# Second mixer's context by head pair, query transposes after its first outputs, tile 0's queries in three parts, values by four slots

**Profile.** One profiled execution on the slowest core, in us unless ns is written; L12 is line 12 of the kernel. 1 busy time (PEld: TensorE's weight loads), 2 busy tenths in 40 slices (PEclk: granted clock), 3 DMA queues, 4 the chain that ended last, 5 costly groups with the idle time before them and its releaser, 6 DMA issues.

```text
span 1894.0 us, 28044 instructions
## 1 busy us (share of the span) xinstructions
PE 1675.4 (88%) x8475; PEld 918.8 (49%) x8475; DVE 1270.5 (67%) x3345; ACT 412.2 (22%) x992; POOL 928.5 (49%) x1130
## 2 busy tenths in 40 slices
PE   6999999998789995999997888989898888989867
PEld 4358777775344442444444443535344343434323
DVE  5469898895466114601235788887978888887854
ACT  2100000001210221100122333333343333333222
POOL 1037666664000451000001677777777777777774
PEclk9989999998789997999998899999999999999899
DMA  4000000002201676000003999999999999999996
GB/s 158 0 1 2 2 2 2 2 2 72 74 28 67 154 155 174 0 0 0 0 0 115 340 398 410 406 410 408 408 409 405 409 408 402 399 401 400 409 410 273
DMA packets 118876, 384.38 MB, mean 203 GB/s; under 512 B 14204, under 2 KB 19708, under 8 KB 118762
## 3 DMA queue, kind: packets, MB, share of 16 engines
q0 software_dynamic: 97536, 348.17, 48.3%
q1 hardware_dynamic: 21226, 34.70, 5.3%
HBM read 368.73 MB, written 14.09 MB: 202 GB/s over the span
## 4 chain that ended last, share of the span: by engine, by line
PE 55%; DVE 14%; DMA 11%; issue 5%; POOL 5%; ACT 2%; DVEq 1%; POOLq 0%; SPq 0%; ACTq 0%
PE PS L1857 13%; PE PS L1567 9%; DMA ARENA<-in_L_ffn_w_dram,WREG 7%; PE PS L1735 5%; PE PS L1544 4%; DVE ARENA L1351 3%; POOL ARENA L684 3%; PE PS L1674 2%; PE PS L1652 2%; PE PS L1826 2%; PE PS L1685 2%; PE PS L1619 2%; PE PS L1772 2%; PE PS L1723 2%; DMA XN<-in_L_ffn_w_dram,WREG 2%
## 5 line engine op out<-in xcount | busy, mean ns | idle before, releaser
L684 POOL DMA_INDIRECT ARENA<-in_L_ffn_w_dram,WREG x416 | 412.5, 992 | 425.8 <-DVE WREG L1325 290.4
L1857 PE MATMUL PS<-ARENA 128*128 128x512 f32 x832 | 395.5, 626 | 81.2 <-ACT ARENA L838 81.2
L838 ACT ACTIVATE ARENA<-ident,WREG 128x128 f32<-128x128 f32 x640 | 231.5, 396 | 522.5 <-DVE WREG L1360 323.2
L606 POOL TENSOR_TENSOR XNT<-WREG,wparts 128x128 bf16 x400 | 212.2, 552 | 219.6 <-issue 128.3
L1857 PEld LDWEIGHTS PS<-ARENA 128*128 128x128 f32 x832 | 162.1, 200 | 289.6 <-issue 169.0
L1567 PEld LDWEIGHTS PS<-XNT,WREG 128*128 128x128 bf16 x2800 | 165.9, 98 | 49.5 <-issue 44.3
L1567 PE MATMUL PS<-XNT,WREG 128*128 128x128 bf16 x2800 | 178.7, 220 | 2.7 <-POOL XNT L606 1.3
L1033 DVE TENSOR_SCALAR WREG<-iota,edgef,windows 128x1280 bf16<-128x1280 int16 x280 | 168.4, 661 | 10.4 <-PE PS L1567 10.4
L1351 DVE CUSTOM_DVE_ANT_0 ARENA<-wparts,ARENA 128x512 f32<-128x512 f32 x208 | 136.9, 691 | 47.1 <-DMA ARENA<-in_L_ffn_w_dram,WREG 46.9
L1351 DVE CUSTOM_DVE_ANT_0 ARENA<-edgef,ARENA 128x512 f32<-128x512 f32 x208 | 135.1, 690 | 33.9 <-DMA ARENA<-in_L_ffn_w_dram,WREG 33.7
L684 POOL DMA_INDIRECT XNT<-in_L_ffn_w_dram,WREG x112 | 109.3, 976 | 38.6 <-issue 31.3
(11 more groups left out here) (353 smaller groups left out, 2224.9 us busy)
## 6 DMA issues: line engine op xcount, KB each, us to landing
ARENA<-in_L_ffn_w_dram,WREG POOLq DMA_INDIRECT x416, 10.6
ARENA<-in_L_ffn_W_dram SPq DMA_DIRECT2D x12, 512.0 KB, 5.4
WREG<-in_L_mix_w_qkv_T_dram SPq DMA_DIRECT2D x1, 3072.0 KB, 9.9
X<-in_x_dram SPq DMA_DIRECT2D x2, 1280.0 KB, 7.6
norm_rows<-XN SPq DMA_DIRECT2D x10, 256.0 KB, 3.2
stream_rows<-X SPq DMA_DIRECT2D x10, 256.0 KB, 2.0
X<-stream_rows SPq DMA_DIRECT2D x10, 256.0 KB, 4.5
out_dram<-X SPq DMA_DIRECT2D x9, 256.0 KB
```

Of the source, the lines that this page charges most:

```text
L606: return pool.tensor_tensor(ohd[o].rearrange("p (q c) -> p q c", q=4), eq32[:, ds(b * WIN, WIN)].unsqueeze(1).to_broadcast([P, 4, WIN]), w ...
L684: pool.indirect_dma_start(slot[n % SLOTS], None, d["L1_ffn_w"], bass.IndirectOffsetOnAxis(ap=rowid[k][:, g:g + 1], axis=0)).then_inc(s_gat ...
L838: act.activation(diag[g % 4], ident[:, :], ACT.Copy, scale=vals[:, g:g + 1]).then_inc(s_dg, 1)
L1857: last = mm(bank(6 + k), diag[g % 4], slot[(t * GPT + g) % SLOTS][:, D:2 * D], start=g == 0, stop=g == GPT - 1)
```

**Old kernel.**

| what | value |
|---|---|
| time, median of 3 (lowest to highest) | 1901.09 us (1896.24 to 1901.55) |
| profiled execution, its own time | 1895.77 us |
| profiled execution, span | 1894.0 us |
| mean granted TensorE clock | 0.949 |
| PE busy | 1675.4 us, 88% |
| DVE busy | 1270.5 us, 67% |
| ACT busy | 412.2 us, 22% |
| POOL busy | 928.5 us, 49% |
| q0 (the gathers among others) | 97536 packets, 348.17 MB, 48.3% of 16 engines' span |

**Task.**

```python
# mixer (8 heads of 64)
q = softmax(q, axis=-1) * scale
k = softmax(k, axis=-2)
context = einsum('bhnd,bhne->bhde', k, v)
out = einsum('bhde,bhnd->bhne', context, q)      # heads joined
out = einsum('bnh,dh->bnd', out, w_out)
out = gamma_layer_norm(out, gamma)
x = x + gnn + out
# product-key feed-forward on queries = layernorm(x)
q = (x @ Wq + bq).reshape(-1, 8, 128)            # 8 heads
s1t, i1 = top_k(s1, 8); s2t, i2 = top_k(s2, 8)   # 256 keys per half
scores, best = top_k(all pairs s1t + s2t, 8)
indices = take_along_axis(all_idx, best)         # of 65536 rows
inner = einsum('bd,bhkd->bhk', x, w_down[indices])
vals = relu(inner) * softmax(scores)
out = einsum('bhk,bhkd->bd', vals, w_up[indices])
x = x + out
```

**Patch.** The context is computed and masked for each head pair by itself, in the banks 6, 7, 2 and 5, and the output-matrix products are interleaved with it. Of the query transposes, tiles 0 and 1 stay ahead of the context and tile 2 comes before the mixer outputs; tiles 3 to 6 come behind the mixer outputs of tiles 0 and 1, and tiles 7 to 9 behind the scores of tile 0's first two heads. Tile 0's head queries come in three parts of two, four and two heads. The values of a head are formed four slots at a time; the last head of the last tile still has them one by one. The signals that hand the score banks and the slots to the last stage are given at two places instead of one.

```diff
@@ -55,6 +55,7 @@
 TK = 8
 GPT = PH * TK
 AHEAD = 2
+HALF = TK // 2
 SLOTS = 23
 EPS = 1e-5
 CONSTANTS = 18
@@ -426,6 +427,8 @@
         s_dg = sem("diagonal_ready")
         s_xo = sem("tile_output_added")
         s_st = sem("tile_stored")
+        QUERY_PARTS = [[(0, range(0, 2)), (1, range(2, 6)), (0, range(6, 8))]]
+        QUERY_PARTS += [[(0, range(0, 4)), (1, range(4, 8))] for t in range(1, T)]
         QUERIES_AFTER = [range(2 * j + 2, 2 * j + 4) for j in range(KD)]
         HIDDEN = [(f, c) for f in range(FB) for c in CHUNKS]
         norm_rows = nc.dram_tensor("norm_rows", [NP, D], F32).ap()
@@ -799,16 +802,19 @@
                 act.wait_ge(s_gx, i + 1)
                 act.activation(GT[:, D * i:D * i + D], bank(2 + i), ACT.Copy).then_inc(s_gxc, 1)
             qT3 = qT1.rearrange("p (j n) -> p j n", j=KD)
-            with act.Fori(0, T // 2) as pair:
-                for k in range(2):
-                    act.wait_ge(s_qt, pair * 2 + (k + 1))
-                    act.activation(qT3[:, :, ds((pair * 2 + k) * P, P)],
-                                   bank(k).rearrange("p (j c) -> p j c", j=KD), ACT.Copy).then_inc(s_qtc, 1)
-            def head_queries(t, half):
-
-                act.wait_ge(s_q4, t * 2 + (half + 1))
-                for h in range(4 * half, 4 * half + 4):
-                    act.activation(qT4[:, P * h:P * h + P], bank(half, P, start=P * (h % 4)), ACT.Identity,
+            def query_transpose_copy(t):
+                act.wait_ge(s_qt, t + 1)
+                act.activation(qT3[:, :, P * t:P * t + P], bank(t % 2).rearrange("p (j c) -> p j c", j=KD),
+                               ACT.Copy).then_inc(s_qtc, 1)
+
+            for t in range(3):
+                query_transpose_copy(t)
+
+            def head_queries(t, part):
+                b, heads = QUERY_PARTS[t][part]
+                act.wait_ge(s_q4, sum(map(len, QUERY_PARTS[:t])) + part + 1)
+                for h in heads:
+                    act.activation(qT4[:, P * h:P * h + P], bank(b, P, start=P * (h - heads[0])), ACT.Identity,
                                    bias=bq4[:, h:h + 1]).then_inc(s_q4c, 1)
 
             def score_exponentials(t, k):
@@ -829,11 +835,10 @@
                         head_queries(t + 2, 0)
                     if more and h == 7:
                         score_exponentials(t + 1, 1 - k)
-                    final = t == T - 1 and h == PH - 1
-                    act.wait_ge(s_vals, t * PH + (h + 1))
+                    part = 1 if t == T - 1 and h == PH - 1 else HALF
                     for g in range(TK * h, TK * h + TK):
-                        if final:
-                            act.wait_ge(s_vals, t * PH + (h + 1) + (g - TK * h))
+                        if g % part == 0:
+                            act.wait_ge(s_vals, (t * GPT + TK * h) // HALF + (g - TK * h) // part + 1)
                         act.wait_ge(s_slot, t * GPT + (g + 1 + SLOTS - 4))
                         act.activation(diag[g % 4], ident[:, :], ACT.Copy, scale=vals[:, g:g + 1]).then_inc(s_dg, 1)
                 if norm:
@@ -859,13 +864,19 @@
             mixer_output(0)
             mixer_deviation(0)
             mixer_output(1)
+            query_transpose_copy(3)
             stream_deviation(0)
+            for t in range(4, 7):
+                query_transpose_copy(t)
             norm_transpose(0, 0)
             mixer_deviation(1)
             stream_deviation(1)
             act.wait_ge(s_w4, 48)
             head_queries(0, 0)
+            for t in range(7, T):
+                query_transpose_copy(t)
             head_queries(0, 1)
+            head_queries(0, 2)
             norm_transpose(1, 1)
             head_queries(1, 0)
             head_queries(1, 1)
@@ -1245,12 +1256,21 @@
             v.wait_ge(s_k1e, KD + 1)
             link(v.reciprocal(ksum1, ksum1))
             v.wait_ge(s_masks, 4)
-            v.wait_ge(s_cx, 1)
-            v.tensor_tensor(ctxT.rearrange("p (j c) -> p j c", j=KD), bank(6).rearrange("p (j c) -> p j c", j=KD),
-                            bmask.unsqueeze(1).to_broadcast([P, KD, P]), ALU.mult).then_inc(s_cxc, 1)
-            for j in range(KD):
+            def mask_context(j):
+                v.wait_ge(s_cx, j + 1)
+                v.tensor_tensor(ctxT[:, P * j:P * j + P], bank((6, 7, 2, 5)[j], P), bmask, ALU.mult).then_inc(s_cxc, 1)
+
+            def scale_output_matrix(j):
                 v.wait_ge(s_m1, j + 1)
                 v.tensor_scalar(M1[:, D * j:D * j + D], bank(3 + j % 2), ksum1[:, j:j + 1], None, ALU.mult).then_inc(s_m1c, 1)
+
+            mask_context(0)
+            mask_context(1)
+            mask_context(2)
+            scale_output_matrix(0)
+            mask_context(3)
+            for j in range(1, KD):
+                scale_output_matrix(j)
 
             def mixer_variance(t):
                 v.wait_ge(s_moc, t + 1)
@@ -1351,14 +1371,11 @@
                         last = v.tensor_tensor_reduce(out=down, in0=xcur[k], in1=down, scale=1.0,
                                                       scalar=0.0, op0=ALU.mult, op1=ALU.add,
                                                       accum_out=inner[:, g:g + 1])
-                        if final:
+                        if (g + 1) % part == 0:
+                            lo, hi = g + 1 - part, g + 1
                             link(last)
-                            v.scalar_tensor_tensor(vals[:, g:g + 1], inner[:, g:g + 1], 0.0, soft[k][:, g:g + 1],
+                            v.scalar_tensor_tensor(vals[:, lo:hi], inner[:, lo:hi], 0.0, soft[k][:, lo:hi],
                                                    ALU.max, ALU.mult).then_inc(s_vals, 1)
-                    if not final:
-                        link(last)
-                        v.scalar_tensor_tensor(vals[:, TK * h:TK * h + TK], inner[:, TK * h:TK * h + TK], 0.0,
-                                               soft[k][:, TK * h:TK * h + TK], ALU.max, ALU.mult).then_inc(s_vals, 1)
                     if norm and h == 2:
                         mixer_variance(t + 2)
                     if norm and h == 3:
@@ -1780,30 +1797,34 @@
                     last = pe.transpose(bank(t % 2, P, start=P * j), QR[:, D * t + P * j:D * t + P * j + P], ident[:, :])
                 last.then_inc(s_qt, 1)
 
+            def context(j):
+                for i in range(KD):
+                    last = mm(bank((6, 7, 2, 5)[j], P), Wq3[:, i, 2 * D + P * j:2 * D + P * j + P],
+                              GT[:, D * i + P * j:D * i + P * j + P], start=i == 0, stop=i == KD - 1)
+                last.then_inc(s_cx, 1)
+
+            def output_matrix(j):
+                pe.wait_ge(s_cxc, j + 1)
+                if j >= 2:
+                    pe.wait_ge(s_m1c, j - 1)
+                mm(bank(3 + j % 2), ctxT[:, P * j:P * j + P], Wo1[:, D * j:D * j + D],
+                   start=True, stop=True).then_inc(s_m1, 1)
+
             pe.wait_ge(s_q1n, T)
             pe.wait_ge(s_q1s, T)
             for t in range(2):
                 query_transpose(t)
             pe.wait_ge(s_gxc, KD)
-            for j in range(KD):
-                for i in range(KD):
-                    last = mm(bank(6, P, start=P * j), Wq3[:, i, 2 * D + P * j:2 * D + P * j + P],
-                              GT[:, D * i + P * j:D * i + P * j + P], start=i == 0, stop=i == KD - 1)
-            last.then_inc(s_cx, 1)
-            for t in range(2, 4):
-                query_transpose(t)
-            pe.wait_ge(s_cxc, 1)
-            for j in range(KD):
-                if j >= 2:
-                    pe.wait_ge(s_m1c, j - 1)
-                mm(bank(3 + j % 2), ctxT[:, P * j:P * j + P], Wo1[:, D * j:D * j + D],
-                   start=True, stop=True).then_inc(s_m1, 1)
-            for t in range(4, T):
-                query_transpose(t)
-            pe.wait_ge(s_qtc, T)
+            context(0)
+            context(1)
+            context(2)
+            output_matrix(0)
+            context(3)
+            output_matrix(1)
+            output_matrix(2)
+            output_matrix(3)
+            query_transpose(2)
             pe.wait_ge(s_m1c, KD)
-            pe.sem_inc(s_scf, 2)
-            pe.sem_inc(s_slot, SLOTS)
 
             def mixer_output(t):
                 if t >= 2:
@@ -1819,11 +1840,13 @@
                     last = pe.transpose(bank(k, P, start=P * i), xnext[k][:, P * i:P * i + P], ident[:, :])
                 last.then_inc(s_xtp[3], 1)
 
-            def queries(t, half):
-
-                for h in range(4 * half, 4 * half + 4):
+            def queries(t, part):
+                b, heads = QUERY_PARTS[t][part]
+                if part == 2:
+                    pe.wait_ge(s_q4c, len(QUERY_PARTS[t][0][1]))
+                for h in heads:
                     for i in range(KD):
-                        last = mm(bank(half, P, start=P * (h % 4)), Wq4[:, 1024 * i + P * h:1024 * i + P * h + P],
```

(11 more changed lines are left out.)

**Predicted.** The prediction took the indirect gathers of 512 KB, at a full DMA (408 GB/s, 1.28 us each), as the bound. It summed 7 us before the stream and 3 us at its end to 10 of 1901.09: 1890.5 us, range 1884 to 1896.5.

**Effect.** New time over old: 0.995, so faster.

| | before | after |
|---|---|---|
| median of 10 runs each | 1897.21 us (1894.62 to 1901.55) | 1887.34 us (1884.89 to 1893.87) |
| ratio to before, 95% interval | | 0.995 (0.9939 to 0.9961) |
| profiled execution, its own time | 1895.77 us | 1886.17 us |
| profiled execution, span | 1894.0 us | 1884.1 us |

What follows compares the result with a forecast made beforehand.

Steps and rivals of the forecast that it cites:

- The start: From the query transposes to the first gather: 4.3 us less 1 us delay, plus 2.7 us; first gather 6 us earlier.
- The pause: At the twenty-first gather's wait for its slot: 4.6 us from earlier queries plus 2.5 us from four-slot values, about 7 us.
- The stream between: Gathers behind the twenty-first keep their rate under a full DMA; halving the values brings nothing per tile.
- back-pressure: Behind the twenty-first gather: later waits for slots come merely from a full DMA; no gain per tile.
- The strongest way to the other side: In every head: one more dependent DVE pair, 0.3 us eighty times, costs up to 24 us, 1910 us; slower 0.03.
- The end: At the drain: with head 6's first four slots done ahead, PE ends near 1887.4 instead of 1890.6, 3.2 us.

**Why the prediction was right, and where a step missed.**

The change made the kernel 9.9 us faster, 1897.21 to 1887.34 us (ratio 0.995, 0.9939 to 0.9961). The prediction was 10 us, and 1890.5 us because it started from a first median of 1901.09. The main cause: the stream of 640 gathers, which fills the last 850 us at nearly the same rate before and after, restarts earlier after its first 20 slots are full, and drains faster at the end. By the traces the restart is worth 8.6 us and the drain 2.9; 1.5 us are lost between. That the sum came out so near to 10 is in part luck: the restart gave 1.6 us more than was forecast, and the stream lost 1.5 us for which the forecast had no term. With the new order of the start alone the kernel took 0.9971 of the time before, with the values by four slots alone 0.9978, and with four-slot values in only two heads, the first of the first tile and the last but one of the last tile, 0.9951 (0.9934 to 0.9967), the whole gain as near as four runs tell.

**The start.** The step was that six fewer transposes, less 1 us of delay for the transposes moved behind, give 3.3 us, and half of the first queries' 5.48 us gives 2.7, so that the first gather starts 6 us earlier. It started 6.6 us earlier (1032.18 to 1025.57). The parts were sized low: the first mixer output moved by 5.4 us (1004.91 to 999.51) where 4.3 was set down, so that the first norm transpose moved by 4.3 us (1014.93 to 1010.60) and not 3.3, and two heads' queries took 2.02 us, not 2.74. The second of these goes with the clock: before, the queries ran in part at the lower level, in the changed kernel at the higher one. The windows of before, then of after (PE busy is first, the granted clock third from the end, where 0.50 is 1.2 GHz and 1.00 is 2.4 GHz):

```profile
1012.00:1014.00 2.00, 0.02 (x1) 0.00 (x0) 1.47 (x3) 0.80 (x2) 0.00 (x0) 1.00 0.00 0
...
1016.00:1018.00 2.00, 1.73 (x10) 1.73 (x10) 1.50 (x3) 0.40 (x2) 0.00 (x0) 0.67 0.02 4
1018.00:1020.00 2.00, 2.00 (x11) 2.00 (x11) 1.31 (x5) 0.29 (x1) 0.00 (x0) 0.50 0.00 0
```

```profile
1012.00:1014.00 2.00, 1.97 (x16) 1.86 (x16) 1.68 (x4) 0.07 (x1) 0.00 (x0) 1.00 0.00 0
...
1016.00:1018.00 2.00, 1.80 (x16) 1.21 (x12) 1.47 (x7) 0.60 (x2) 0.00 (x0) 1.00 0.06 12
1018.00:1020.00 2.00, 1.17 (x8) 0.96 (x9) 1.85 (x7) 1.08 (x2) 0.00 (x0) 1.00 0.00 0
```

Why the clock held is not shown. Before, PE stood idle from 1012 to 1014.9 ahead of the queries, and in the changed kernel transposes fill that gap; but with the same transposes in the gap and four heads in the first part the clock fell to 0.50 behind it all the same, and those four heads took 5.44 us, against 5.47 before.

It did not all arrive. The two-head queries end at 1014.05, but ACT copies them only at 1015.24, since its program has tile 1's deviation ahead of the copy and that waits for DVE until 1015.04: some 1.1 us.

**The pause.** POOL looks for slots once in four gathers, so after twenty of the 23 slots it stands until the first slot comes back through DVE, ACT and PE. The step was that the slots' first return moves by 4.6 us for the later heads and tile 1's queries, and by 2.5 us more for the values of four slots instead of eight: 7 us. It was 8.6. The values gave 2.4 to 2.5: with them put back to eight the twenty-first gather stood at 1058.24 instead of 1055.74. The term mis-sized is the other: the first product moved by 6.2 (1055.76 to 1049.59). Tile 1's queries, which stand ahead of it, began 5.7 us earlier, 0.3 of which arose ahead of the change, and took 0.6 us less. Timeline of PE before, then after:

```profile
1041.60 10.16 PE L1826 MATMUL PS<-XNT,WREG 128*128 128x128 f32 x64 [0.69 <-ACT XNT L856]
```

```profile
1035.89 9.59 PE L1849 MATMUL PS<-XNT,WREG 128*128 128x128 f32 x64 [0.69 <-ACT XNT L861]
```

That 0.6 us was not forecast and is luck as far as is known: with the values by four alone, in the old order, the same 64 products took 8.80 us. The mechanism of the pause was right.

**The stream between.** The step was that the gathers run against a full DMA, so that splitting the values of every head brings nothing there. The second half is right in its sum: in 77 of the 79 newly split heads it can be left out without a measurable loss. The first half is the step that failed. With half the bytes of each gather (one run, 1909.01 us, beside 1899.72 for the kernel before) the DMA share fell to 0.68, and the stream did not speed up; from the twenty-first gather to the last product it took 845.9 us instead of 822.4. What paces it is POOL, which needs 1.01 + 0.30 us a gather in the changed kernel, all of the 1.31 us that one takes there (664 us for 506 gathers). In that stretch, from 1144 to 1808 us, it waits for no slot; there is only the gap of 0.30 us that stands before every gather.

Before the change it did wait for slots in between, and the prediction called this back-pressure. Behind the twenty-first gather POOL's timeline has 13 idle times of 0.41 to 2.48 us, 8.0 us more in all than the usual gap, 12 of them at the gathers where it looks for slots. The two longest:

```profile
1076.43 1.19 POOL L684 DMA_INDIRECT ARENA<-in_L_ffn_w_dram,WREG  x1 [2.48 <-PE PS L1857]
...
1869.19 1.20 POOL L684 DMA_INDIRECT XNT<-in_L_ffn_w_dram,WREG  x1 [2.35 <-PE PS L1857]
```

The changed kernel has one, of 3.05 us, so 2.8 us more than the gap: earlier slots do take 5.2 us of waiting out of the stream. It is given back: the mean of a gather instruction from the twenty-first on rises from 0.990 to 1.006 us, 10.3 us over 620, while the last product comes 8.3 us after the last gather's start instead of 12.0. Sum: 10.3 - 5.2 - 3.6 = 1.5 us, the loss of the stream. The other traces go the same way: the mean was 0.990 us with the new order and values by eight, 1.011 with the old order and values by four, and 1.010 with values by four and tile 0's queries in two parts. Why the instructions grow is not shown. So splitting every head brings nothing in between, but not because the bytes bind. DMA and POOL are so close here (408 GB/s would be 1.28 us a gather) that the windows alone could not tell them apart.

The Trainium skill, page "DMA: Bandwidth & Descriptors", section on the anatomy of one DMA, gives the data part of such a transfer as bytes / 436 GB/s; an estimate from it for 512 KB is 1.20 us a gather. The trace's 404 to 408 GB/s lie below that rate; this leaves room for a limit other than the bytes and does not show one.

**The strongest way to the other side**, that the extra pair of DVE instructions a head lets DVE set the slots' return and costs up to 24 us, did not come. The stream was 822.4, 824.0 and 824.9 us in the three kernels that split every head (the whole change, the values alone, and the change with tile 0's queries in two parts) and 820.9, 821.9 and 821.7 in the three that do not (before, the order alone, and two heads alone): 2.3 us of difference between the means, from one trace each. The timed runs do not resolve it: the kernel with two split heads took 0.9951 of the time before, that with all of them 0.995.

**The end.** The step was that PE no longer enters the last head with the whole one before it undone, 3.2 us. It was 2.9 us, 8.8 to 5.9 from last product to end. With the values back to eight the drain was 8.9 us.

Open: whether computing tile 0's queries in three parts is worth anything at the end. Without it the first gather came 2.4 us later and the restart 2.2 us later in the trace, yet the timed ratio was 0.9946 (0.993 to 0.9963).

**What to carry to other kernels.**

A ring of slots that is full before its first consumer starts restarts when the first slot comes back, so at the start one counts to that slot and at the end from the last arrival; splitting a batch pays in those two places, and in between only if the return of slots sets the pace for long. Where the bytes' rate and the issuing engine's rate lie within a few per cent, a share of 1.0 does not say which binds: compare the issuer's busy time plus its fixed gap with the stretch, and halve the bytes to see. The same 64 query products took 8.80 to 10.23 us from one trace to the next, which is enough to pass for part of a change: read the granted clock and the time of unchanged work beside each difference.

**What was not expected of the hardware.**

Halving the bytes made each gather instruction on POOL longer, 1053 ns on average against 1012. An instruction takes 0.93 us at least and up to 1.47. It is mostly 0.94 us while DVE searches maxima in PSUM, and many long ones lie beside the products with their two SBUF operands. Timeline of the changed kernel:

```profile
1404.10 0.69 DVE L1371 CUSTOM_DVE_ANT_0 ARENA<-edgef,ARENA 128x512 f32<-128x512 f32 x1 [1.06 <-DMA ARENA<-in_L_ffn_w_dram,WREG]
1404.14 1.46 POOL L687 DMA_INDIRECT ARENA<-in_L_ffn_w_dram,WREG  x1 [0.30 <-issue]
...
1408.20 0.42 DVE L1309 FIND_INDEX8 WREG<-WREG,PS 128x8 uint32<-128x256 f32 x1
1408.42 0.94 POOL L687 DMA_INDIRECT XN<-in_L_ffn_w_dram,WREG  x1 [0.30 <-issue]
...
1410.64 0.67 DVE L1371 CUSTOM_DVE_ANT_0 ARENA<-edgef,ARENA 128x512 f32<-128x512 f32 x1
1410.91 1.22 POOL L687 DMA_INDIRECT XN<-in_L_ffn_w_dram,WREG  x1 [0.30 <-issue]
```

By the timelines from 1144 to 1808 us it depends on when the gather starts. In the changed kernel 78 of 505 gathers start 0.15 to 0.45 us after a product does; all 78 took 1.07 us or more, 1.135 on average, and the others 0.987. With half the bytes they were 142 of 490, again all long (1.147 on average, the others 1.016), which is a good part of the rise but not all of it. Products are not alone in this, as some gathers with no product beside them are long too, and no run took the products away, so that one instruction holds up the other is a reading and not shown. The Trainium skill, page "GPSIMD Engine Reference", section 1, Specifications, says that GpSimd shares its SBUF interfaces with VectorE and contends with VectorE instructions that have two SBUF inputs; these rows agree with that. Which part of a gather instruction waits, and why with half the bytes more of them start in that stretch of a product, stays open.
